# Third token tile of a ViT/RWKV block: fp32 products in two column groups instead of three-part float32r products, with a new order on every engine

### What is the reference?

```python
def fp4_quant_dequant(x):          # blocks of 16 along the last dim
    scale = jnp.maximum(jnp.max(jnp.abs(xb), axis=-1, keepdims=True) / 6.0, 1e-12)
    idx = jnp.searchsorted(_MID, jnp.abs(xb / scale))
    return (_GRID[idx] * jnp.sign(xb / scale) * scale).reshape(shape)

def fp4_linear(x, w):
    return jnp.einsum('bsk,nk->bsn', fp4_quant_dequant(x), fp4_quant_dequant(w))

gate = fp4_linear(x, w_gate)       # 256 -> 704
y = fp4_linear(x, w_up)            # 256 -> 704
h = jax.nn.silu(gate) * y
return fp4_linear(h, w_down)       # 704 -> 256
```

### Which lines change?

The third tile's input is kept undivided (`x_full`), and so are all gate and up weights (`gu_full`), beside the divided ones that tiles 0 and 1 still use. The third tile's gate and up products become fp32 matmuls with 64 stationary columns, one for output rows 0 to 63 and one for rows 64 to 127, alternating. Its down products are split in the same way, 128 output columns each, so its result has 128 rows of 128 columns and is stored by two transfers from two queues. Units 0, 1 and 12 take the fused rounding on DVE, and the orders of all lists are new: among others the roundings of units 0, 2 and 3 move from POOL to DVE, the last steps of unit 10 move from DVE to POOL, and the mixing weights are loaded ahead of the last weight part. The core of the diff:

```diff
-TOKENS_AT = [0] * LAST + [HALF]
-X_WIDTH = 3 * HALF
+X_WIDTH = max(n + n % 2 for n in COUNT[:LAST])
...
-FUSED = (6, 7, 8, 11, 13, 14, 15, 16)
+FUSED = (0, 1, 6, 7, 8, 11, 12, 13, 14, 15, 16)
...
+        gu_full = sb("gu_full", [P, KC, 2 * INNER])
...
-        x_dqt = [sb(f"x_dqt{part}", [P, TILES, KC, X_WIDTH], F32R) for part in range(2)]
+        x_dqt = [sb(f"x_dqt{part}", [P, LAST, KC, X_WIDTH], F32R) for part in range(2)]
+        x_full = sb("x_full", [P, KC, HALF])
...
             load_part(0)
             load_part(1)
+            load_patches(0)
+            load_embed(0)
             load_positions()
-            load_embed(0)
-            load_patches(0)
             load_embed(1)
             load_part(2)
             load_patches(1)
             load_down()
             load_patches(2)
+            load_mixing()
             load_part(3)
-            load_mixing()
             for j in range(TILES):
                 bank, used = bank_of("dn", j)
                 sp.wait_ge(free[bank], used + 1)
-                for r0, r1 in STORES[j]:
-                    sp.dma_start(out_v[FIRST[j] + r0:FIRST[j] + r1, :], res[r0:r1, j, :]).then_inc(s_out, 16)
-            sp.wait_ge(s_out, 16 * sum(len(rows) for rows in STORES))
+                if j == LAST:
+                    sp.dma_start(out_v[FIRST[j]:, 0:P], res[0:HALF, j, 0:P]).then_inc(s_out, 16)
+                else:
+                    for r0, r1 in STORES[j]:
+                        sp.dma_start(out_v[FIRST[j] + r0:FIRST[j] + r1, :], res[r0:r1, j, :]).then_inc(s_out, 16)
+            sp.wait_ge(s_out, 16 * (sum(len(rows) for rows in STORES[:LAST]) + KC))
...
+                if j == LAST:
+                    nc.scalar.activation(h2[0:n, j, 0:P], banks[bank][0:n, 0:P], ACT.Copy)
+                    nc.scalar.activation(h2[n:2 * n, j, 0:P], banks[bank][0:n, P:C], ACT.Copy).then_inc(free[bank], 1)
+                else:
+                    nc.scalar.activation(h2[0:n, j, :], banks[bank][0:n, 0:C], ACT.Copy).then_inc(free[bank], 1)
...
+                src = banks[bank][:, 0:KC * P].rearrange("p (k n) -> p k n", k=KC)[:, :, 0:n]
+                if j == LAST:
+                    nc.scalar.activation(x_full[:, :, :], src, ACT.Copy).then_inc(free[bank], 1)
+                else:
+                    nc.scalar.activation(x_dqt[0][:, j, :, 0:n], src, ACT.Copy).then_inc(s_xhi, 1)
...
+            def weights_full(part, k):
+
+                bank, used = bank_of("wt", part, k)
+                act.wait_ge(full[bank], used + 1)
+                lo, hi = P * W_PARTS[part][0], P * W_PARTS[part][1]
+                nc.scalar.activation(gu_full[:, k, lo:hi], banks[bank][:, 0:hi - lo], ACT.Copy).then_inc(s_full, 1)
...
+            def store_second_half():
+
+                bank, used = bank_of("dn", LAST)
+                act.wait_ge(free[bank], used + 1)
+                act.dma_start(out_v[FIRST[LAST]:, P:C], res[HALF:2 * HALF, LAST, 0:P]).then_inc(s_out, 16)
...
-            magic(0)
+            block_inverse(1)
+            round_fused(0)
+            scaled(1)
+            back_fused(0)
             others()
-            block_inverse(1)
-            scaled(1)
-            back_by_m(0)
-            magic(1)
-            round_by_m(1)
-            back_by_m(1)
+            round_fused(1)
+            dequant(0)
...
+            def gate_up_last(j, p):
+
+                cn = TILE_PIECES[j][p][1]
+                bank, used = bank_of("xt", j)
+                pe.wait_ge(free[bank], used + 1)
+                pe.wait_ge(s_full, KC * len(W_PARTS))
+                ps, done = take("gu", j, p)
+                both = lambda ap: ap.rearrange("p (g c) -> p g c", g=2)
+                for k in range(KC):
+                    for half in range(2):
+                        c0 = LAST_STARTS[p][half]
+                        last = nc.tensor.matmul(both(ps[half * HALF:(half + 1) * HALF, 0:2 * cn]), x_full[:, k, :],
+                                                both(gu_full[:, k, :])[:, :, c0:c0 + cn],
+                                                start=(k == 0), stop=(k == KC - 1))
...
+                    begin = p == 0 and i == 0
+                    if j < LAST:
+                        last = nc.tensor.matmul(ps[0:n, 0:C], h_dqt[0:rows, j, at, t0:t0 + n], dn_t[0:rows, c, :],
+                                                start=begin, stop=end)
+                        continue
+                    for d in range(KC):
+                        last = nc.tensor.matmul(ps[d * HALF:(d + 1) * HALF, 0:P], h_dqt[0:rows, j, at, t0:t0 + n],
+                                                dn_t[0:rows, c, d * P:(d + 1) * P], start=begin, stop=end)
...
             gate_up(1, 2)
             turn_x(2)
+            turn_down(1)
             turn_down(0)
-            turn_down(1)
-            leave_x_rest(2)
-            gate_up(2, 0)
+            gate_up_last(2, 0)
+            turn_h(0, 1)
+            turn_down(2)
             turn_h(0, 0)
-            turn_h(0, 1)
-            gate_up(2, 1)
+            gate_up_last(2, 1)
```

More of the change, by code:

```diff
@@ L234, in build @@
         s_wt = sem("weight_high_part_ready")
+        s_full = sem("weight_full_ready")
         s_rest = sem("weight_low_part_left")
@@ L343, in constants @@
                     nc.gpsimd.memset(pad.bitcast(F32), 0.0).then_inc(s_pad, 1)
-                for part in range(2):
-                    sides = x_dqt[part][:, LAST, :, :].rearrange("p k (s t) -> p k s t", t=HALF)[:, :, 0:3:2, :]
-                    nc.gpsimd.memset(sides.bitcast(F32), 0.0).then_inc(s_pad, 1)
                 pool.wait_ge(s_const, CONSTANTS)
@@ L398, in _ @@
             dequant(2)
-            round_by_m(3)
             ln3_small(0)
@@ L403, in _ @@
             dequant(3)
+            back_by_m(4)
             ln3_small(1)
-            back_by_m(5)
+            dequant(4)
             ln3_small(2)
             dequant(7)
-            back_by_m(4)
+            back_by_m(5)
             dequant(5)
-            dequant(4)
+            round_by_m(10)
             dequant(8)
-            round_by_m(10)
+            back_by_m(10)
             round_by_m(9)
+            dequant(10)
             back_by_m(9)
@@ L416, in _ @@
             dequant(11)
-            dequant(13)
             dequant(12)
             dequant(14)
+            dequant(13)
         @block.scalar
@@ L521, in x_rest @@
                 act.wait_ge(s_xrest, j + 1)
-                t0 = TOKENS_AT[j]
-                nc.scalar.activation(x_dqt[1][:, j, :, t0:t0 + n],
+                nc.scalar.activation(x_dqt[1][:, j, :, 0:n],
                                      banks[bank][:, 0:KC * P].rearrange("p (k n) -> p k n", k=KC)[:, :, 0:n],
@@ L578, in _ @@
             magnitude(0)
+            first_factors()
+            magnitude(1)
+            weights_full(0, 0)
+            weights_full(0, 1)
+            weights_out(0, 0)
             negative_identity()
-            magnitude(1)
-            first_factors()
+            weights_out(0, 1)
             norm(0)
@@ L584, in _ @@
             affine(0)
+            weights_rest(0, 0)
+            residual(0)
             own_part(0, 2)
             own_part(0, 0)
-            residual(0)
+            own_part(0, 1)
             norm(1)
             residual(1)
-            own_part(0, 1)
-            weights_out(0, 0)
+            weights_rest(0, 1)
             affine(1)
-            weights_out(0, 1)
+            norm(2)
+            residual(2)
             receptance(0)
-            magnitude(3)
[L596 to L604, removed]
+            affine(2)
+            weights_out(1, 0)
+            own_part(1, 2)
+            own_part(1, 0)
+            own_part(1, 1)
+            magnitude(4)
+            magnitude(3)
+            weights_full(1, 0)
+            weights_full(1, 1)
             receptance(1)
-            weights_out(1, 0)
+            weights_full(2, 0)
+            x_norm(0)
+            weights_full(2, 1)
             weights_out(1, 1)
             weights_out(2, 0)
-            weights_rest(1, 0)
-            x_norm(0)
             weights_out(2, 1)
@@ L613, in _ @@
             weights_rest(1, 1)
-            magnitude(5)
[L615 to L621, removed]
+            weights_rest(2, 0)
+            keep_residual(0)
+            magnitude(6)
+            weights_rest(1, 0)
+            weights_rest(2, 1)
+            weights_full(3, 0)
+            weights_full(3, 1)
+            weights_out(3, 0)
+            weights_out(3, 1)
+            x_norm(1)
+            x_out(0)
+            magnitude(5)
             x_rest(0)
-            weights_out(3, 1)
+            weights_rest(3, 1)
+            weights_rest(3, 0)
             magnitude(7)
[L625 to L628, removed]
             x_norm(2)
             keep_residual(2)
+            gate(0, 0)
             gate(0, 1)
+            keep_residual(1)
             x_out(1)
@@ L634, in _ @@
             x_rest(1)
-            magnitude(9)
```

(200 more changed lines are left out.)

5 lines of the change are left out of this document (1 added, 4 removed), and 14 rows, old and new, of the table BANK_JOBS.

### What does the profiler show before the change?

One profiled execution on the slowest core, in us unless ns is written; L12 is line 12 of the kernel. 1 busy time (PEld: TensorE's weight loads), 2 busy tenths in 40 slices (PEclk: granted clock), 3 DMA queues, 4 the chain that ended last, 5 costly groups with the idle time before them and its releaser, 6 DMA issues.

```text
span 68.6 us, 1177 instructions; the slowest of 8 cores (67.9 to 68.6 us)
## 1 busy us (share of the span) xinstructions
PE 61.7 (90%) x349; PEld 50.1 (73%) x349; DVE 54.9 (80%) x162; ACT 39.9 (58%) x100; POOL 35.8 (52%) x69
## 2 busy tenths in 40 slices
PE   0899999999999997997989969999999999999920
PEld 0899999898766984886854648597888898886600
DVE  0039979997799999999999896799999899995020
ACT  0761619203799869999697677957439556333000
POOL 5700090099579079753996619999579073200000
PEclk9999999999999999999999999999999999999999
DMA  0698999999930000000000000000000000002201
GB/s 0 178 228 237 257 305 309 305 281 306 367 143 5 0 0 10 0 5 0 0 0 0 0 0 0 10 0 0 0 0 0 0 0 0 0 10 59 84 0 38
DMA packets 2179, 5.38 MB, mean 78 GB/s; under 512 B 394, under 2 KB 892, under 8 KB 2044
## 3 DMA queue, kind: packets, MB, share of 16 engines
q1 hardware_dynamic: 2028, 5.29, 26.3%
q10 hardware_dynamic: 144, 0.01, 0.2%
HBM read 4.99 MB, written 0.30 MB: 77 GB/s over the span
## 4 chain that ended last, share of the span: by engine, by line
PE 42%; DVE 23%; DMA 18%; issue 6%; SPq 5%; ACT 1%; DVEq 0%
DMA dn_nat<-in_w_down 18%; PE bank L1106 18%; PE bank L1143 12%; DVE mixed L764 8%; PE bank L1059 3%; PE bank L1120 2%; PE bank L1176 2%; SPq L267 2%; DVE s_sb L774 2%; DVE sk_sb L784 2%; DVE bank L678 2%; SPq L271 2%; DVE bank L691 1%; PE bank L1068 1%; PE bank L1003 1%
## 5 line engine op out<-in xcount | busy, mean ns | idle before, releaser
L1106 PE MATMUL bank<-gu_t,x_dqt 128*111 128x512 f32 (+5 forms) x60 | 13.4, 365 | 0.1
L1003 PE MATMUL bank<-ident 128*128 128x128 f32 x70 | 11.6, 337 | 2.0 <-POOL cst L336 2.0
L1003 PEld LDWEIGHTS bank<-ident 128*128 128x128 f32 x70 | 11.0, 248 | 2.6 <-POOL cst L336 2.0
L1106 PEld LDWEIGHTS bank<-gu_t,x_dqt 128*128 128x128 f32 (+2 forms) x60 | 9.5, 183 | 1.8 <-ACT gu_t L557 0.5
L1143 PE MATMUL bank<-dn_t,h_dqt 128*111 128x256 f32 (+5 forms) x36 | 8.8, 380 | 0.0
L1023 PE MATMUL bank<-w_t,patch_t 128*111 128x256 f32 (+2 forms) x36 | 8.3, 379 | 0.0
L309 POOL TENSOR_TENSOR gu_nat<-gu_nat,q_abs 128x768 f32<-128x768 f32 (+1 forms) x3 | 4.6, 1535 | 6.7 <-DVE q_abs L705 6.7
L1044 PE MATMUL bank<-mixed,att_t 128*128 128x111 f32 (+1 forms) x48 | 7.4, 302 | 0.5 <-issue 0.5
L1044 PEld LDWEIGHTS bank<-mixed,att_t 128*128 128x128 f32 x48 | 6.6, 191 | 1.1 <-issue 1.1
L321 POOL TENSOR_TENSOR gu_nat<-gu_nat,q_scale 128x768 f32<-128x768 f32 (+1 forms) x4 | 5.5, 1386 | 3.4 <-DVE gu_nat L315 3.3
L1023 PEld LDWEIGHTS bank<-w_t,patch_t 128*111 128x111 f32 (+2 forms) x36 | 5.9, 165 | 1.8
(11 more groups left out here) (97 smaller groups left out, 132.3 us busy)
## 6 DMA issues: line engine op xcount, KB each, us to landing
gu_nat<-in_w_gate_up SPq DMA_DIRECT2D x3, 384.0 KB, 5.7
att_t<-in_w_mix SPq DMA_DIRECT2D x1, 1024.0 KB, 14.5
w_t<-in_w_embed SPq DMA_DIRECT2D x2, 384.0 KB, 8.4
dn_nat<-in_w_down SPq DMA_DIRECT2D x1, 704.0 KB, 12.7
patch_t<-in_patches SPq DMA_DIRECT2D x1, 363.0 KB, 10.8
patch_t<-in_patches SPq DMA_DIRECT2D x1, 333.0 KB, 8.1
gu_nat<-in_w_gate_up SPq DMA_DIRECT2D x1, 256.0 KB, 12.6
patch_t<-in_patches SPq DMA_DIRECT2D x1, 192.0 KB, 12.7
```

The costliest lines, as they stand in the source:

```text
L1003: nc.tensor.matmul(banks[bank][:, 0:P], ident[:, :], ident[:, :], start=True, stop=True)
L1106: last = nc.tensor.matmul(both(ps[0:n, 0:2 * cn]), x_dqt[a][:, j, k, t0:t0 + n], both(gu_t[w][:, k, :])[:, :, c0:c0 + cn], start=(a == w = ...
```

### What were the times without the change?

| | |
|---|---|
| time, median of 3 runs | 70.5 us (70.41 to 70.5) |
| profiled execution, its own time | 70.44 us |
| its span in the profile, slowest core | 68.6 us (cores 67.9 to 68.6) |
| PE busy | 61.7 us, 90% |
| DVE busy | 54.9 us, 80% |
| ACT busy | 39.9 us, 58% |
| POOL busy | 35.8 us, 52% |
| granted clock of TensorE | 0.999 to 1.0 on all cores |
| loaded | 5.38 MB in 2179 packets, all but a little of it before 20 us |
| chain that ended last | PE 42%, DVE 23%, DMA 18%, issue 6% |

### What did the forecast say?

The prediction took TensorE to bound the kernel from 36 us on, with nearly full DVE limiting the back part's gain and DVE and ACT busy in front. Back -2.2 plus front +0.8 gave -1.4 us, so 69.1 us, range 67.6 to 70.7.

### Did it help?

New time over old: 0.9604, so faster.

The changed kernel takes 67.85 us (median of 4 runs) against 70.5 us before; the ratio is 0.9604, 95% interval 0.9558 to 0.965. One of the four runs, at 74.08 us, fell in a slower state with a lower granted clock on one die; the median counts it, the ratio doesn't. The profiled execution took 67.45 us, with a span of 65.6 us on its slowest core and a granted clock of 1.0 on all cores.

What follows compares the result with a forecast made beforehand.

Steps and rivals of the forecast that it cites:

- The third tile's gate and up products at 2.5 us and its down products at 1.4 us: Third tile on TensorE: column groups side by side cut gate and up from 4.2 to 2.5 us, down from 2.75 to 1.4.
- The price of 0.92 us for a 512-column fp32 matmul: Third tile's products: 512 columns priced at 0.92 us, from 0.46 us for each 256-column fp32 matmul in the down products.
- The strongest way to be slower, column groups one after the other, at 71.3 us: Third tile: gate and up take 5.0 us, down stays 2.75, front dearer, kernel 71.3 us; chance of any slower result 0.17.
- DVE lets only 2 to 2.5 us of the back part through: Kernel's end: of 3.1 us less TensorE work, busy DVE lets about 2 to 2.5 us through.
- The 2 us forecast from it to the end: After the last dequantising: transposing, copying, halved down product and sum take about 2 us, where 3.9 us passed before.
- the 1 us that the prediction gave it for unit 10 and unit 12: DVE near the end: moving unit 10's end to POOL and fusing unit 12 give DVE back about 1 us.
- The front pays 0.8 us net: Front: large roundings on DVE and weight copies on ACT, partly offset by fused roundings and later unit 5, cost 0.8 us.
- Eight more weight copies on ACT: Front: ACT, busy 6.18 of 7 us, gets eight more weight copies at up to 0.49 us; within the 0.8 us net.
- The chain, which the prediction had on TensorE from 36 us on: From 36 us to the last result waits stay on TensorE, so savings there can shorten the kernel if DVE's quantising keeps up.
- Unit 5's later steps as an offset: Front: later steps of unit 5, with fused roundings, offset part of the added work; no size of its own, 0.8 us net.

### Why was the prediction right in direction and half the size?

The main cause of the measured outcome: the third tile's fp32 matmuls of the two column groups run side by side. With all of them sent to one column group and nothing else of their work changed, the three stages took 3.58, 1.44 and 2.78 us instead of 1.87, 0.80 and 1.49, and the kernel 71.49 us in one run, 1.008 of before instead of 0.960. The second cause weighs about as much: the new orders keep this gain and add to it. With the new orders and the old products the kernel took 0.984 of before, with the new products in the old orders 0.986, with both 0.960; so each is worth some 2.5% once the other is there.

**The third tile's gate and up products at 2.5 us and its down products at 1.4 us.** Right. They took 2.67 and 1.49 us, where the kernel before had 4.17 and 2.75. The price of 0.92 us for a 512-column fp32 matmul came from the 256-column ones of the old trace; two of them side by side took 0.94 us on average (1.87 us for two pairs). The Trainium skill, "TensorE: Matmul & The Clock Gate", section "Part 3: Packing small matmuls — row/col tiling", states that the array can be addressed in tiles of 32 by 32 that run several matmuls at once, with the column tile set by where the output starts in PSUM, and gives 2.38 times for three tiles of 32 columns. This case's traces agree: 1.8 to 1.9 times for two groups of 64 columns in fp32.

**The strongest way to be slower, column groups one after the other, at 71.3 us.** It did not happen in the change. Made to happen, with all these matmuls in one column group, it gave stages of 5.02 and 2.78 us, as forecast (5.0 and 2.75), and 71.49 us in one run. That the time came so close is luck. The forecast's own terms, 0.8 us more for the products and 0.8 us more for the front, give 70.5 + 0.8 + 0.8 = 72.1 us and not 71.3, and the front did not cost 0.8 us in that run either: tile 0's products started 0.7 us earlier than in the kernel before (40.5 against 41.2).

**DVE lets only 2 to 2.5 us of the back part through.** The size was right: the last sum moved 2.9 us, of which 0.8 us had been there when tile 1's products ended (50.58 before, 49.80 after), so the back part gave 2.1 us. The stages and the dropped division step (0.14 us) come to 2.9 us there; 0.44 us went to a down transpose that now stands behind tile 1 instead of within it, and the rest to small waits such as the first down product's (1.05 instead of 0.87 us). The reason was wrong for the changed kernel, so the size was met by luck. From tile 0's products on its chain stays on TensorE until the last sum, and the last dequantised piece lies ready for 0.8 us. The 2 us forecast from it to the end were 2.9. DVE's room at the end (1.3 us of six, before 0.3) has grown by about the 1 us that the prediction gave it for unit 10 and unit 12; the two were not run by themselves. DVE's pace is a limit where the lists are left as they were: with the new products in the old orders, TensorE waits until 58.52 us for a hidden piece of tile 1, and the saving of the gate and up products is gone.

**The front pays 0.8 us net.** This is the step that failed, in sign: the front gave 0.8 us. It added up DVE's own instructions: large roundings at up to 0.89 us each, on an engine that was 93% busy. But two of DVE's mixing instructions in that busy time were not working. One with 0.32 us of work lasted 1.72 us, from just after POOL began a rounding of 1.71 us until that rounding ended; another pair lasted 1.61 us beside one of 1.25 us. In the changed kernel, with the roundings on DVE, no mixing instruction lasts over 0.40 us. In the kernel before, moving just these two roundings to DVE gave DVE 1.63 us more work and made the kernel faster (0.989 of before, 0.984 to 0.994), because the two mixing pairs became 2.30 us shorter; in the changed kernel, moving them back to POOL made it 0.987 of before instead of 0.960. So tile 1's products ended 0.8 us earlier instead of 0.8 us later, which is 1.6 us between sum and result, more than the whole miss of 1.25 us (69.1 against 67.85). The Trainium skill, "SBUF — State Buffer", section "Who interferes with whom", states that a VectorE instruction with two SBUF inputs contends with a GpSimd instruction that reads SBUF, that the port pair they share is an exclusive lock, and that issue order decides which of the two blocks. The trace agrees: the mixing step reads two SBUF tensors, it started second, and it ended with POOL's instruction. The second scan and the products with the key beside later POOL work, with one input in PSUM, kept their lengths.

**Eight more weight copies on ACT.** They were counted within those 0.8 us, and this part of the front did pay. The chain, which the prediction had on TensorE from 36 us on, runs over four ACT copies from 38.2 to 40.1 us. Two of the new copies are among them, 0.66 us right ahead of tile 0's products, and ACT was 2.5 us busier over the kernel. From the second scan to tile 0's first product 8.4 us pass with them and 7.9 us with the new orders and no such copies (medians of the eight cores), so they cost about 0.5 us there. The new orders alone started tile 0's products 1.3 us earlier than before (39.9 against 41.2 us); with the copies 0.8 us of it are left (40.4).

**Unit 5's later steps as an offset.** Put back ahead of the mixing, these 1.5 us of DVE work cost about 0.4 us (68.25 us, 0.966 of before instead of 0.960). The two intervals overlap (0.961 to 0.972 and 0.956 to 0.965), but the stretch itself is about 0.5 us longer in the traces. The direction was right and the size small.

The exact split of the front's gain stays open. The roundings of units 2 and 3 on DVE are shown to be worth about 1.1% in the old kernel, and 2.7% in the new one together with the waits that stand behind them there. What the load order and the fused units 0 and 1 bring was not run by itself.

### What carries over to other kernels?

If an output tile has at most 64 rows, put its column halves into two column groups of the array and alternate between them: for fp32 the time nearly halved here (1.8 to 1.9 times), and the halved stage at the very end of the kernel came through with the old orders as well as with the new ones. Before adding up an engine's busy time as work, look at the maximum duration beside the median of each group of instructions: a DVE instruction several times its own median next to a POOL instruction of that same length was waiting here, and work moved from POOL to DVE can then make DVE faster. The saving on TensorE in the middle of the kernel was kept only where the lists of the engines that feed it were brought forward as well. And a core that began late can hide or feign half a microsecond: take the distance between two steps, over all cores, before reading a start time.

### What did the runs show of the hardware?

Two fp32 matmul streams with 64 stationary columns, alternating between output rows 0 to 63 and 64 to 127, took 1.87 us for 512 columns (two pairs), 0.80 us for 192 and 1.49 us for 128 columns (six pairs). In one column group they took 3.58, 1.44 and 2.78 us, close to what a matmul with up to 128 stationary columns costs at the same width (0.43 us for 256 columns in the down products of tiles 0 and 1).

A POOL elementwise rounding of 128x768 (1.7 us) stretched a DVE instruction of 0.32 us to 1.72 us. While it ran, ACT's instructions beside it kept their usual 0.55 us. It also goes the other way. In the changed kernel, where DVE does that rounding, a POOL instruction on one column lasts until DVE is done; the same one took 0.21 us in the kernel before.

```profile
19.26 0.96 DVE L314 TENSOR_TENSOR gu_nat<-gu_nat,q_abs 128x768 f32<-128x768 f32 x1
19.41 0.86 POOL L332 TENSOR_TENSOR ln<-mv,cst 121x1 f32<-121x1 f32 x1 [2.06 <-DVE mv L771]
```
